# Spreading the clearing DMAs of two scatter buffers over the loop, and setting the table floor in the third chunk

## The edit

`zero_fill` takes a list of quarters. Buffer 0 is cleared as before. Buffer 1 is cleared one quarter at a time in iterations 2, 5, 8 and 11, buffer 2 in iterations 20, 25, 30 and 35, each ahead of that iteration's `rank_out`. The nine DMAs of the table floor leave the start and are issued one by one in iterations 46, 48, ..., 62, with the wait for `s_tabi` at 46. A new one-element activation stands between ScalarE's wait for `s_const` and its wait for `s_split`.

```diff
+FILLS = {m: (b, (k,)) for b, first, gap in ((1, 2, 3), (2, A0[1] + 4, 5)) for k in range(4) for m in (first + k * gap,)}
...
-            def zero_fill(b):
+            def zero_fill(b, quarters):
...
-                for k in range(4):
+                for k in quarters:
                     act.dma_start(view[:, k * w:(k + 1) * w].rearrange("p (r c) -> p r c", r=n),
...
             act.wait_ge(s_zrow, 1)
-            zero_fill(0)
+            zero_fill(0, range(4))
...
-            act.wait_ge(s_tabi, 1)
-            view = tab_dram.rearrange("(p r) c -> p (r c)", p=P)
-            for h in range(9):
+            def floor_fill(h):
+                view = tab_dram.rearrange("(p r) c -> p (r c)", p=P)
                 act.dma_start(view[:, h * floor_w:(h + 1) * floor_w],
                               big_a.rearrange("p g n -> p (g n)")[:, 0:floor_w]).then_inc(s_tst, 16)
...
             act.wait_ge(s_const, 1)
+            a_.activation(f_e[:, 0:1], ones_f[:, 0:1], ACT.Copy)
             act.wait_ge(s_split, 1)
             for m in range(NM):
-                if m == 1:
-                    zero_fill(1)
-                if m == A0[1] + 4:
-                    zero_fill(2)
+                if m in FILLS:
+                    zero_fill(*FILLS[m])
...
+                if m == A0[2]:
+                    act.wait_ge(s_tabi, 1)
+                if m % 2 == 0 and 0 <= m - A0[2] < 18:
+                    floor_fill((m - A0[2]) // 2)
                 rank_out(m)
```

## The computation

```python
h = relu(layernorm(x))
aggr = segment_sum(edge_attr_64, src, num_segments=12500)   # layer 1: a sum by SOURCE
x = x + relu(concat([h, aggr]) @ W1 + b1) @ W2 + b2
h = relu(layernorm(x)); z = h @ W_fc.T                       # layer 2: attention by DESTINATION
a = z[src] @ blk0 + z[dst] @ blk3 + edge and moment terms
w = softmax of leaky_relu(a) over the edges of one destination
x = x + segment_sum(w * (z[src] + ez), dst)
```

## Baseline

| | |
|---|---|
| median of 3 runs | 4373.44 us (4370.5 to 4374.32) |
| the profiled execution, its own time | 4374.66 us |
| its span | 4372.8 us |
| busy: PE, PEld, DVE, ACT, POOL | 2328.2, 1894.1, 2996.3, 2104.8, 3021.7 us |
| granted TensorE clock, mean | 0.548 of full speed |
| moved in DRAM | 202.21 MB read, 102.65 MB written |

### Profiler output for the unedited kernel

One profiled execution on the slowest core, in us unless ns is written; L12 is line 12 of the kernel. 1 busy time (PEld: TensorE's weight loads), 2 busy tenths in 40 slices (PEclk: granted clock), 3 DMA queues, 4 the chain that ended last, 5 costly groups with the idle time before them and its releaser, 6 DMA issues.

```text
span 4372.8 us, 59009 instructions
## 1 busy us (share of the span) xinstructions
PE 2328.2 (53%) x12234; PEld 1894.1 (43%) x12235; DVE 2996.3 (69%) x9228; ACT 2104.8 (48%) x8934; POOL 3021.7 (69%) x3168
## 2 busy tenths in 40 slices
PE   3436666657777887879987333333333333333332
PEld 1125445545665675768877232222222222222222
DVE  6726655566667777878765777767777677777776
ACT  1648777777777777742032333333333333333332
POOL 2767777777777777777203777777777777777774
PEclk7556555555555556655578555555555555555555
DMA  9263333334443444445315222222222221112212
GB/s 291 52 190 77 82 79 86 82 78 95 95 95 83 101 101 96 106 99 110 75 20 41 36 37 36 36 35 36 36 35 36 35 35 35 36 36 35 36 35 81
DMA packets 727228, 308.45 MB, mean 71 GB/s; under 512 B 660868, under 2 KB 660996, under 8 KB 726793
## 3 DMA queue, kind: packets, MB, share of 16 engines
q1 hardware_dynamic: 610093, 156.83, 18.8%
q0 software_dynamic: 100352, 105.37, 10.8%
q10 hardware_dynamic: 16476, 43.13, 3.0%
HBM read 202.21 MB, written 102.65 MB: 70 GB/s over the span
## 4 chain that ended last, share of the span: by engine, by line
POOL 47%; issue 19%; PE 12%; DVE 8%; DMA 6%; ACT 5%; ACTq 2%; DVEq 1%; SPq 1%; POOLq 0%
POOL zg L596 28%; POOL sorted_dram L569 19%; PE half_banks L907 7%; DMA z_sb<-sorted_dram 4%; ACT half_banks L767 1%; DVE work L1232 1%; ACT z_sb L645 1%; DMA sorted_dram<-ea_sb,idx 1%; PE half_banks L1054 1%; ACTq L613 1%; ACT ohp L661 1%; ACT ohj L663 1%; DVE half_banks L1562 1%; DVE work L1592 1%; DVE half_banks L1559 1%
## 5 line engine op out<-in xcount | busy, mean ns | idle before, releaser
L569 POOL DMA_INDIRECT sorted_dram<-ea_sb,idx x1568 | 1523.7, 972 | 563.4 <-issue 466.1
L596 POOL DMA_INDIRECT zg<-z_dram,idx x1568 | 1489.2, 950 | 607.3 <-issue 606.1
L907 PE MATMUL half_banks<-z_sb,zg 128*128 128x65 f32 x4536 | 1013.1, 403 | 433.4 <-DVE work L1232 403.8
L907 PEld LDWEIGHTS half_banks<-z_sb,zg 128*128 128x128 f32 x4536 | 961.4, 313 | 604.7 <-DVE zg L1245 595.1
L767 ACT ACTIVATE half_banks<-half_banks,f_s 128x80 f32<-128x80 f32 x1568 | 358.6, 316 | 776.6 <-DVE half_banks L1562 776.6
L1065 PE MATMUL low_banks<-ident,f_top 128*80 128x128 f32 x196 | 85.2, 435 | 1063.8 <-DVE f_top L1595 1063.8
L645 ACT ACTIVATE z_sb<-z_sb 128x98 f32<-128x98 f32 x1568 | 420.3, 270 | 462.8 <-DVE z_sb L1169 402.5
L1232 DVE TENSOR_TENSOR work<-work,half_banks 128x65 f32 x2268 | 490.7, 216 | 141.6 <-PE half_banks L907 65.2
L661 ACT ACTIVATE ohp<-trow,zg 128x128 bf16<-128x128 f32 x1568 | 476.7, 386 | 163.9 <-PE half_banks L885 155.6
L1065 PEld LDWEIGHTS low_banks<-ident,f_top 128*80 128x80 f32 x196 | 27.9, 142 | 1101.8 <-DVE f_top L1595 1101.8
L1245 DVE TENSOR_TENSOR zg<-half_banks,away 128x256 f32<-128x256 f32 x1134 | 472.7, 418 | 2.0 <-issue 1.0
(11 more groups left out here) (277 smaller groups left out, 3289.1 us busy)
## 6 DMA issues: line engine op xcount, KB each, us to landing
z_sb<-sorted_dram SPq DMA_DIRECT2D x567, 132.0 KB
ea_sb<-in_edge_attr_dram SPq DMA_DIRECT2D x195, 256.0 KB
sorted_dram<-ea_sb,idx POOLq DMA_INDIRECT x1568
zg<-z_dram,idx POOLq DMA_INDIRECT x1568, 2.4
sorted_dram<-big_b ACTq DMA_DIRECT2D x4, 3465.0 KB, 32.2
sorted_dram<-big_b ACTq DMA_DIRECT2D x4, 3333.0 KB, 30.8
f_t<-t_dram SPq DMA_DIRECT2D x196, 40.0 KB, 2.9
sorted_dram<-big_b ACTq DMA_DIRECT2D x4, 1881.0 KB, 22.7
```

Source lines behind the costliest of these rows:

```text
L569: g_.indirect_dma_start(out=sorted_dram[BUF[c]][:, :], out_offset=bass.IndirectOffsetOnAxis(ap=idx[:, m % 4, g:g + 1], axis=0), in_=ea_sb[ ...
L596: g_.indirect_dma_start(out=zg[:, s, g, 0:ZW], out_offset=None, in_=z_dram[:, :], in_offset=bass.IndirectOffsetOnAxis(ap=idx[:, s, g:g + 1 ...
L907: ins = t_.matmul(banks[4 + n % 2][:, u * AW:(u + 1) * AW], oh_step[:, n % 2, u, :], es_sb[:, n % 4, u, 0:AW], start=True, stop=True)
```

## On the chip

New time over old: 0.991, so faster.

The changed kernel takes 4334.12 us in the median (4333.16 to 4335.34), the kernel before 4373.88 us beside it: 39.8 us less, a ratio of 0.991 with a 95% interval of 0.9893 to 0.9928. The forecast was 4336.1 us in a range of 4327 to 4350. A repeat on another chip gave 4334.07 us against 4371.0, 36.9 us less. The profiled execution has a span of 4331.9 us and a time of 4333.7 us.

What follows compares the result with a forecast made beforehand. GpSimd's scatters were taken as the bound in the first half. Savings of 2.3 + 16.4 + 18.6 = 37.3 us from the profiled 4374.66 gave 4337.4, adjusted by 1.2 to the median: 4336.1 us, range 4327 to 4350.

Steps and rivals of the forecast that it cites:

- swallowed at the end: Late chunks: TensorE and VectorE set the pace, so earlier scatters don't shorten the run; about 4373 us, chance 0.05.
- Term 1: Start: without floor DMAs and with the table load hidden in a wait, the first rank_out starts 2.3 us earlier.
- Term 2: Before macro 1: GpSimd's 16.73 us idle falls to the ordinary 0.30 once buffer 1's block is gone, saving 16.4 us.
- Term 3: Before macros 21 and 22: stalls of 17.0 and 1.6 us go with buffer 2's block, saving 18.6 us; quarters cost 0.
- The long scatter that stays: Scatter at 110.47 us taking 7.27 us instead of 0.96: blamed on VectorE's 6.69 us instruction, so its 6.3 us stay.

Runs made afterwards that it cites:

- second profile of before: The kernel before the change, unchanged, profiled a second time; first scatter at 60.73 us, last scatter at 2105.37 us.
- buffer 1 alone: Kernel before with only buffer 1 cleared by quarters (macros 2, 5, 8, 11), floor and buffer 2 as before: 4354.81 us, ratio 0.9963.
- One macro apart: Changed kernel with buffer 2's quarters at macros 20, 21, 22, 23 instead of five apart: 4338.91 us against the changed kernel's 4334.07.

## Looking back

### Why the prediction was right

*Bound and direction.* GpSimd's scatters were the bound, and the time taken from their stalls came through to the end: last scatter 40.0 us earlier, span 40.9 us shorter, time 39.8 us less. The rival "swallowed at the end" had its place where it was looked for, at macros 188 to 194, where GpSimd waits up to 3.1 us a macro in every kernel of the study; the whole tail moved forward.

*Term 1, the start: 2.3 us forecast, 3.5 us measured* (60.73 to 57.22, second profile of before against the changed kernel; 4.0 against the first). This is the term that was mis-sized. It was ScalarE's readiness minus VectorE's product, both from one execution in which VectorE's chain happened to run 1.7 us late and so hid part of ScalarE's lateness. The hidden table load is worth 1.3 to 1.5 us of it. The first scatter is not the whole term, however. Macro 0's scatters now fall on other work of VectorE and take 13.3 us instead of 11.7, so that they end at 70.52 us, 2.3 us earlier than the 72.86 of before and where the forecast had them; macro 1's own scatters lost 3.2 us to VectorE before and lose 1.3 now. Only behind macro 1 is the whole gain of the start there.

*Term 2, buffer 1: 16.4 us forecast.* The step before macro 1 went to the ordinary one, which takes 16.4 us from the first profile and 15.9 from the second; buffer 1 alone gave 16.3 us. What the forecast didn't see is that about 5 us of this stall could also have been had by moving the floor alone.

*Term 3, buffer 2: 18.6 us forecast, 18.6 measured alone.* The agreement to a tenth is luck: the two stalls together came to 18.6 us in the first profile and to 19.9 in the second. The cost of the quarters was taken as 0 because the lead is renewed between them. No cost was measured, and the sizes fit: in the changed kernel the lead falls by 12.2, 8.2, 6.0 and 8.2 us behind the four quarters (9 each forecast) and grows by about 3 us a macro at first. But five macros don't renew it in full. It stood at 18.7, 17.8, 15.1 and 11.5 us ahead of the four falls, and the last two values are about those of the kernel before at macros 30 and 35 (15.1 and 9.6), where no clearing ran: the lead shrinks there anyway. One macro apart, 4.3 us come back.

*The long scatter that stays.* It stayed at 7.26 us, under the same instruction of VectorE, 14.8 us earlier (13 forecast), and cutting that instruction removed it. The rule of the Trainium skill that spoke against this ("SBUF — State Buffer", "Who interferes with whom") infers that a tensor_tensor doesn't hold descriptor generation. This trace doesn't agree: the scatter took 7.26 us beside a tensor_tensor of 6.69 us. The same section of the Trainium skill says that on trn2 a tensor_reduce never contends with GpSimd. With this the trace agrees: beside 6.67 us of it the scatters took 0.96 us.

*Sum.* 37.3 forecast, 39.8 measured, and 36.9 in the repeat. Of the difference 1.2 us are from term 1, and the rest is within what one execution, or one set of them, differs from another. After the last scatter alone the profiled executions took between 2264 and 2269 us, whatever the kernel, so a difference of 2 us can't be assigned there.

### What to carry to other kernels

In this kernel a bulk DMA that nobody needed yet cost nothing by its bytes, but by what stood behind it: the queue that issued it while its forerunners were in flight, the other queues that were held in that time, and the small loads that came late. Measure the lead of the bound engine's supplier along the loop, and put the bulk in pieces no larger than the lead, at least so far apart that the lead is renewed, or in one block where the lead is large and no small load is waited for. When a term is a difference of two engines' readiness, take it from more than one execution.

### What the runs showed of the hardware

- A VectorE tensor_tensor with both inputs in SBUF (f32, 6.69 us) stopped GpSimd's indirect DMA for its whole length: 7.26 us instead of 0.96. In 14 pieces it cost 1.6 us of excess. VectorE's scan of 1.79 us (two inputs in SBUF) has a like effect: of the scatters beside the six scans in the sort loop the longest takes 1.3 to 2.5 us, in every profile.
- Four DMAs of 3.4 MB in a row held ScalarE's queue for 19.7 us (0.37, 0.58, then 18.66 for two); apart from each other, each took 0.36 to 0.46 us. With such a block in flight SyncE's small issues were held too, up to 13.4 us for one.
- GpSimd's first affine_select waited 10.4 to 11.3 us in all profiles but one, where it was 12.28, with or without 7.5 MB of clearing in flight; the DMA engines were full in both cases.
